# A gated delta-rule scan and the stage behind it: the order of the key loads, of the PSUM ring and of three engines' work

## What was changed

In the scan, SyncE issues a chunk's key load at the head of its turn, ahead of the loads of the decay rows and of the normed inputs. In the ring, the two fills of the keys (`kc`) move from the first and second place of a step to the fourth and fifth, while TensorE still fills them first; the first gate's fill stands, and runs, ahead of the query transposes. GpSimd's masking of the decays waits for `kb`. VectorE takes over the emptying of `Y` from ScalarE. The matmuls of `O` that don't need `u` all stand ahead of those that do. ScalarE's three sums over pieces of the FFN weights each move to an earlier place in the step. In the pipeline, VectorE forms `x3` ahead of the head sums, and ScalarE empties the transposed `x2` ahead of the squares.

```diff
-                  ... "Y": "act", "E": "act", "G": "act"}
+                  ... "Y": "dve", "E": "act", "G": "act"}
...
-        f = [("kc", a, i) for i in (0, 1)] + [("E", a, i) for i in range(4)] if pre else []
+        f = [("E", a, 0), ("E", a, 1), ("E", a, 2), ("kc", a, 0), ("kc", a, 1), ("E", a, 3)] if pre else []
         f += level(0)
+        f += [("G", a, 0)] if pre else []
         f += [("qt", l)] if lev else []
-        f += [("G", a, 0)] if pre else []
         f += level(1)
...  ps_sync
         for s in range(-3, NT):
             r, l, a, d = s, s + 1, s + 2, s + 3
+            if 0 <= a < NT:
+                ...
+                if a >= 2:
+                    Y.wait_ge(*pe("kc", a - 2, 1))
+                Y.dma_start(out=kr0_t[b], in_=s_k[:, :, cs]).then_inc(*ld_k0[b].done(a))
             if 0 <= d < NT:
                 ...
                 if d >= 2:
                     Y.wait_ge(*pe("G", d - 2, 3))
                 Y.dma_start(out=xnb_t[b], in_=s_xn[:, d, :, :]).then_inc(*ld_xn[b].done(d))
-            if 0 <= a < NT:
-                ...
-                if a >= 2:
-                    Y.wait_ge(*pe("kc", a - 2, 1))
-                Y.dma_start(out=kr0_t[b], in_=s_k[:, :, cs]).then_inc(*ld_k0[b].done(a))
...  ps_pool
                 G.wait_ge(*ac("e", a))
+                G.wait_ge(*ve("kb", a))
...  ps_tensor
                 level(l, 0)
+            if pre:
+                gate(a, 0)
+            if lev:
                 T_.wait_ge(*ld_q0[l % 2](l))
                 ...
                 mm.then_inc(*pe.done("qt", l))
-            if pre:
-                gate(a, 0)
-            if lev:
                 level(l, 1)
...
-                T_.wait_ge(*ac("out", "Y", r, 1))
+                T_.wait_ge(*ve("out", "Y", r, 1))
...
                 for i in range(4):
-                    T_.wait_ge(*ac("out", "U", r, i))
                     bank_free(T_, "O", r, i)
                     ...
+                for i in range(4):
+                    T_.wait_ge(*ac("out", "U", r, i))
                     for q in range(4):
                         hh = 4 * i + q
                         mm = T_.matmul(bank("O", r, i)[:, hs(q, 128)], bt_t[:, hs(hh, 128)], u_t[:, hs(hh, 128)],
...  ps_act
                 S.activation(sq_t, bankb("qt", l), AF.Square).then_inc(*ac.done("out", "qt", l))
+            if rec:
+                sums(s, 0)
             if pre:
                 silu(a, 0)
...
                 level(l, 4)
             if rec:
-                sums(s, 0)
+                sums(s, 1)
             if pre:
                 silu(a, 2)
             if rec:
                 ...
-                sums(s, 1)
+                sums(s, 2)
             if pre:
                 silu(a, 3)
...
-            if lev:
-                pf3 = pf_t.rearrange("p (h t) -> p h t", h=16)
-                for x in (0, 1):
-                    S.wait_ge(*pe("Y", l, x))
-                    S.activation(pf3[0:64, 8 * x:8 * x + 8, 64:128], ...).then_inc(*ac.done("out", "Y", l, x))
-            if rec:
-                sums(s, 2)
...  ps_vector, behind the copies of X and ahead of P0
+                for x in (0, 1):
+                    V.wait_ge(*pe("Y", l, x))
+                    V.tensor_copy(pf3[0:64, 8 * x:8 * x + 8, 64:128], ...).then_inc(*ve.done("out", "Y", l, x))
...  cc_act
             if C:
                 rstd_3(c)
+            if B:
+                x2f_out(b)
             if a + 1 < NT:
                 squares(a + 1)
-            if B:
-                x2f_out(b)
...  cc_vector
                 V.tensor_tensor(vst_t, two("V", d), bvb_t, OP.add).then_inc(*ve.done("out", "V", d))
-            if a + 1 < NT:
-                head_sums(a + 1)
             if C:
                 ...
                 V.tensor_scalar(x3_t[c % 2], r3_t, mv3_t[:, 0:1], rs3_t,
                                 OP.subtract, OP.mult).then_inc(*ve.done("x3", c))
+            if a + 1 < NT:
+                head_sums(a + 1)
```

More of the change, by code:

```diff
@@ L565, in program @@
                   "khT": "act", "kbT": "act", "U": "act", "KK": "dve", "O": "act", "KU": "dve", "QK": "dve",
-                  "PT": "act", "X": "dve", "N0": "act", "N21": "act", "Y": "act", "E": "act", "G": "act"}
+                  "PT": "act", "X": "dve", "N0": "act", "N21": "act", "Y": "dve", "E": "act", "G": "act"}
     LEVEL = (("L.M", "L.N"), ("L.M", "L.N", "L.P"), ("L.M", "L.N", "L.P"), ("L.M", "L.N", "L.P"),
@@ L633, in ps_sync @@
             r, l, a, d = s, s + 1, s + 2, s + 3
+            if 0 <= a < NT:
+                b = a % 2
+                cs = slice(a * CC, (a + 1) * CC)
+                if a >= 2:
+                    Y.wait_ge(*pe("kc", a - 2, 1))
+                Y.dma_start(out=kr0_t[b], in_=s_k[:, :, cs]).then_inc(*ld_k0[b].done(a))
             if 0 <= d < NT:
@@ L644, in ps_sync @@
                 Y.dma_start(out=xnb_t[b], in_=s_xn[:, d, :, :]).then_inc(*ld_xn[b].done(d))
-            if 0 <= a < NT:
-                b = a % 2
-                cs = slice(a * CC, (a + 1) * CC)
-                if a >= 2:
-                    Y.wait_ge(*pe("kc", a - 2, 1))
-                Y.dma_start(out=kr0_t[b], in_=s_k[:, :, cs]).then_inc(*ld_k0[b].done(a))
             if 0 <= l < NT:
@@ L1022, in ps_act @@
                 S.activation(n21_t[64:128, :], bankb("N21", a)[64:128, :], AF.Copy).then_inc(*ac.done("out", "N21", a))
-            if lev:
-                pf3 = pf_t.rearrange("p (h t) -> p h t", h=16)
-                for x in (0, 1):
-                    S.wait_ge(*pe("Y", l, x))
-                    S.activation(pf3[0:64, 8 * x:8 * x + 8, 64:128], bank("Y", l, x)[0:64, :].rearrange("p (h t) -> p h t", h=8),
-                                 AF.Copy).then_inc(*ac.done("out", "Y", l, x))
-            if rec:
-                sums(s, 2)
     def ps_vector(V):
@@ L1132, in ps_vector @@
                     V.tensor_copy(x_t[0:64, x * 512:(x + 1) * 512], bank("X", l, x)[0:64, :]).then_inc(*ve.done("out", "X", l, x))
+                for x in (0, 1):
+                    V.wait_ge(*pe("Y", l, x))
+                    V.tensor_copy(pf3[0:64, 8 * x:8 * x + 8, 64:128], bank("Y", l, x)[0:64, :].rearrange("p (h t) -> p h t", h=8)
+                                  ).then_inc(*ve.done("out", "Y", l, x))
             if pre:
```

## The program it belongs to

```python
q, k, v = conv_silu(x @ q_w.T), conv_silu(x @ k_w.T), conv_silu(x @ v_w.T)   # 16 heads, 64 / 64 / 128
beta, g = sigmoid(x @ b_w.T), -exp(A_log) * softplus(x @ a_w.T + dt_bias)
k = k - mean(k); q, k = l2norm(q) * DK ** -0.5, l2norm(k)
def step(S, inp):
    qt, kt, vt, bt, gt = inp
    S = S * jnp.exp(gt)[..., None, None]
    v_new = (vt - jnp.einsum('bhk,bhkv->bhv', kt, S)) * bt[..., None]
    S = S + jnp.einsum('bhk,bhv->bhkv', kt, v_new)
    return S, jnp.einsum('bhk,bhkv->bhv', qt, S)
o = rmsnorm(scan(step)) * silu(x @ g_w.T) @ o_proj_w.T @ out_proj_w.T
x = layernorm(x + o)
x = layernorm(x + ternary_ffn(hadamard(x)))                     # 1024 -> 1024
x = layernorm(x + local_attention(x))                           # window of 257
x = layernorm(x + down(silu(gate(x)) * up(x)))                  # ternary, 1024 -> 4096 -> 1024
```

## The kernel as it stood

| | us |
|---|---|
| median of 3 executions | 2523.65 |
| lowest and highest | 2507.64, 2544.08 |
| the profiled execution, its own time | 2502.94 |
| its span on the slowest core (core 5) | 2501.4 |
| busy in that span: TensorE, VectorE, ScalarE, GpSimd | 2084.9, 1478.7, 1442.3, 315.2 |

### Its profile

How to read it: one execution, slowest core, us unless ns; L and a number is a source line. 1 busy time by engine, 2 the same in 40 slices (tenths; PEclk the granted TensorE clock), 3 DMA queues, 4 the chain that set the end, 5 groups by cost and what they waited for, 6 DMA issues and landing times.

```text
span 2501.4 us, 58063 instructions; the slowest of 8 cores (2474.5 to 2501.4 us)
## 1 busy us (share of the span) xinstructions
PE 2084.9 (83%) x22280; PEld 1233.9 (49%) x22280; DVE 1478.7 (59%) x1893; ACT 1442.3 (58%) x1917; POOL 315.2 (13%) x200
## 2 busy tenths in 40 slices
PE   2699946888887887867789999977899999999997
PEld 2344414555555665654566666653444444444443
DVE  2489975666766776745555555544555555555552
ACT  5567755777777777856677777752333333333331
POOL 0000002322421313211122222111000000000000
PEclk9999968788788888868999999988999999999998
DMA  7941123456555446396676666675122122122121
GB/s 173 190 139 73 71 81 82 129 150 174 139 147 157 125 141 180 108 257 217 211 238 213 211 215 215 201 251 190 34 70 58 43 68 60 43 64 55 26 51 34
DMA packets 223546, 330.26 MB, mean 132 GB/s; under 512 B 146992, under 2 KB 160688, under 8 KB 215216
## 3 DMA queue, kind: packets, MB, share of 16 engines
q1 hardware_dynamic: 202736, 212.18, 29.0%
q0 software_dynamic: 13632, 64.04, 10.4%
q10 hardware_dynamic: 6912, 50.33, 6.2%
HBM read 260.17 MB, written 84.21 MB: 138 GB/s over the span
## 4 chain that ended last, share of the span: by engine, by line
PE 52%; DVE 21%; issue 10%; DMA 8%; ACT 7%; SPq 2%; DVEq 0%; ACTq 0%; POOL 0%; POOLq 0%
PE banks L2121 9%; PE banks L2108 8%; DVE cv_sb L479 8%; PE banks L745 6%; PE banks L769 6%; PE banks L1416 6%; DMA zone_sb<-s_k 3%; PE banks L1475 2%; DMA xt_sb<-xtok 2%; PE banks L1505 2%; DMA s_q<-post_sb 1%; PE banks L1430 1%; ACT g_sb L2199 1%; PE banks L754 1%; DVE var_sb L1747 1%
## 5 line engine op out<-in xcount | busy, mean ns | idle before, releaser
L2108 PE MATMUL banks<-gw_sb,xqT_sb 128*128 128x512 fp8e4 x1024 | 243.3, 381 | 18.8 <-ACT g_sb L2199 17.7
L2108 PE MATMUL banks<-wgu_sb,xqT_sb 128*128 128x512 fp8e4 x1024 | 241.9, 379 | 0.0
L479 DVE SCALAR_TENSOR_TENSOR cv_sb<-pre_sb,convs_sb,cv_sb 128x2048 f32<-128x2048 f32 x96 | 225.7, 2351 | 22.7 <-ACT cv_sb L381 13.0
L2288 DVE SCALAR_TENSOR_TENSOR zone_sb<-banks,xs_sb,g_sb 128x512 bf16<-128x512 f32 x128 | 94.6, 748 | 190.0 <-ACT g_sb L2199 81.5
L2199 ACT ACTIVATE g_sb<-banks,xs_sb 128x512 bf16<-128x512 f32 x128 | 84.8, 686 | 181.1 <-PE banks L2108 139.3
L694 POOL TENSOR_TENSOR zone_sb<-e_sb,c_strict_sb 128x2048 f32<-128x2048 f32 x16 | 72.1, 4507 | 781.0 <-ACT e_sb L966 781.0
L2108 PEld LDWEIGHTS banks<-gw_sb,xqT_sb 128*128 128x128 bf16 x1024 | 97.9, 98 | 138.9 <-issue 29.5
L2108 PEld LDWEIGHTS banks<-wgu_sb,xqT_sb 128*128 128x128 bf16 x1024 | 100.3, 98 | 120.9 <-issue 0.3
L769 PE MATMUL banks<-gw_sb,zone_sb 128*128 128x512 bf16 x512 | 154.8, 458 | 5.3 <-DVE vb_sb L1097 5.1
L1050 DVE TENSOR_TENSOR pl_sb<-pl_sb,banks 128x512 bf16<-128x512 bf16 x128 | 84.7, 681 | 80.8 <-PE banks L745 80.2
L2121 PE MATMUL banks<-wm_sb,hT_sb 128*128 128x512 fp8e4 x512 | 118.5, 386 | 7.6 <-DMA hT_sb<-zone_sb 7.6
(11 more groups left out here) (287 smaller groups left out, 4370.8 us busy)
## 6 DMA issues: line engine op xcount, KB each, us to landing
wf_sb<-wg ACTq DMA_DIRECT2D x16, 1024.0 KB, 6.4
wf_sb<-wu ACTq DMA_DIRECT2D x16, 1024.0 KB, 6.6
wf_sb<-wd ACTq DMA_DIRECT2D x16, 1024.0 KB, 7.1
wr_sb<-wg SPq DMA_DIRECT2D x32, 512.0 KB, 4.7
wr_sb<-wu SPq DMA_DIRECT2D x32, 512.0 KB, 5.1
wr_sb<-wd SPq DMA_DIRECT2D x32, 512.0 KB, 4.9
xt_sb<-xtok SPq DMA_DIRECT2D x16, 512.0 KB, 6.8
s_v<-post_sb SPq DMA_DIRECT2D x16, 512.0 KB, 2.6
```

Source lines behind the costliest of these rows:

```text
L479: V.scalar_tensor_tensor(cv, pre[:, i:i + T], convs_t[:, jj * 4 + i:jj * 4 + i + 1], cv, OP.mult, OP.add).then_inc(*ve.done("cv", jj))
L2108: mm = T_.matmul(pb[bank], xqT_t[c % 2][:, k * 128:(k + 1) * 128], t[:, o:o + 512], start=(k == 0), stop=(k == NCH - 1))
```

## Forecast, written ahead of the run

The prediction took TensorE's ordered stream to bound both stages. Gains of 36 + 25 + 24 + 25 = 110 us, off 2523.65, gave about 2414 us; it predicted 2415 us, 2365 to 2465 in 8 of 10 cases.

## Timing with the edit

Change in run time: -2.8%.

| | before | after |
|---|---|---|
| median, us | 2516.2 (2507.64 to 2544.08, 4 executions) | 2443.91 (2440.36 to 2444.88, 4 executions) |
| the profiled execution, its own time | 2502.94 | 2444.88 |
| its span | 2501.4 (core 5) | 2443.3 (core 0) |

The ratio is 0.9723 with a 95% interval of 0.9687 to 0.9759: 2.8% faster.

The account below looks back on a forecast made before the run.

Parts of the forecast that it names:

- The keys' load: Scan, start of each step: keys loaded a step ahead, so 13 of 14 key waits go, 36 us gained.
- The smaller moves: Y emptied by VectorE, the weight sums' new places and the order of O: counted as nothing.
- The ring: Scan, level 0: key fills moved to fourth and fifth place remove most of 31.8 us of bank waits, 25 us gained.
- The clock: Scan, head of each step: TensorE's clock of 0.50 recovers once the stops go; half of 48 us counted, 24 us.
- The pipeline: Pipeline: x3 formed ahead of the head sums cuts TensorE's 32.5 us wait; 25 us gained, the rest becoming quantizer waits.
- The way to the other side: Scan: weight sum ahead of the first gate's silu awaits its load, holding ScalarE: 140 us lost, about 2554 us.

## Review

### Why the range held and the sum was too large

The main cause of the 2.8% is, in the scan, the early load of the keys with ScalarE cleared to follow it, and in the pipeline that TensorE no longer waits for x3. The scan went from 762.0 to 727.5 us and the pipeline from 547.6 to 523.1 (medians of the cores). With the key load alone put back the scan took 758.5 us, so that without it only 3.5 of the scan's 34.5 us are left; by itself, in the kernel before, it takes 21 us off the scan, and with ScalarE relieved beside it 42.5.

The prediction said faster, 2415 us in 2365 to 2465; 2443.9 was measured. Its sum was 110 us: 86 from waits that go, 24 from TensorE's clock. Of the 59 us that came off the two stages 28 are time in which TensorE no longer stands, and 30 are the same matmuls in less busy time, at a higher granted clock. So the waits were sized three times too large, because most of what was taken away came back as waits on ScalarE and, in the pipeline, on the quantizer's chain; the clock gave a little more than counted, some 12 us of it in the pipeline, where the sum had none. That the range held owes something to this.

**The keys' load, 36 us: right in the changed kernel, wrong as a term by itself.** The sum took the wait for the keys, less its entry into the stage, as time gained. The wait fell from 71.5 to 34.3 us, and what is left is this entry, as said. (35.6 us was that of the profiled core; on the seven others the same waits held 15 to 28 us.) But with this load moved alone the kernel gained only some 20 us: the keys' matmuls ran earlier, and ScalarE, which still emptied Y and formed a weight sum ahead of the keys' squares, did not follow; level 0 then waited 53.2 us instead of 31.8 for the keys' banks. TensorE stood as long as before, 156.4 us for 157.3; the gain was 18.7 us less busy time.

**The smaller moves, "nothing": wrong in both directions.** Y on VectorE and the sums earlier in the step clear ScalarE at the step's head. With them beside the early load the scan fell from 740.9 to 719.5 us, ring and gate unchanged; some 6 us of this came at the scan's end, where the last sum is ready earlier. But the place that the first sum got, ahead of the first gate's silu, cost time again.

**The ring, 25 us: the step that failed.** The prediction said that the keys' banks, moved to the fourth and fifth place, "are wanted again only by the query transposes and level 1, behind a whole gate". That is so, and the 31.8 us of bank waits did vanish. What it left out is what the moved fills hold up in their turn. With the gate ahead of the transposes, the first KS matmuls (the keys times the state), eight places on, take the gate's bank. Its silu stands on ScalarE behind the square of the later transposes, a sum of 2.1 us and a table load of 1.28 us, and TensorE waited 43.0 us there, in 14 waits. Level 0, which now takes the decays' banks instead of the keys', and the gate waited 14.2 us more. With the ring and the gate put back in their old order the bank waits returned (36.0 us), the KS wait shrank to 3.2 us, and the scan took 710.9 us, 12 to 17 less than with the new order. So the term was not a gain of 25 us, which would have made that kernel 1% slower, and by the scan's medians it was a loss of 12 to 17. That it was a loss isn't shown by whole executions: their ratios, 0.9697 and 0.9723, overlap in their intervals. With the sum alone moved behind level 1 the KS wait fell to 20.0 us and the scan to 712.8 us: the sum is about half of that wait.

**The clock, 24 us: right in size, not shown in its reason.** The prediction expected the clock back because the stops go. TensorE's busy time in the scan fell by 20.6 us for the same matmuls on the profiled cores, by 18.6 in the medians. But with the key load moved alone it fell by 18.7 us though TensorE stood as long as before, so less standing in sum isn't the reason; what is stays open. The standing time of the scan, which was to fall by 61, fell by 14.5 because of the new waits.

**The pipeline, 25 us: right in the number, half of it by another way.** The stage lost 24.5 us, and the kernels that kept its old order took 546.7 to 548.6 us in it. The wait for x3 fell from 32.5 to 7.0 us. The prediction let the rest of it, some 7.5 us, turn into a wait in the quantizer's chain; 21.9 us did, in 13 steps, for xq, whose scaling on ScalarE stands behind the ternary pieces of the next layer's weights. So TensorE stood only 12.6 us less, and the other half, 11.7 us, is its busy time, at a granted clock of 0.96 to 0.97 instead of 0.94 to 0.95, which the sum didn't have. The stage's two edits were not tried apart. By the step shown after the change the earlier emptying of x2 is worth little: x2 was ready at 1293.8 and wanted at 1295.4, and behind the 2 us of squares it would have come about 0.3 us late (an estimate from the rows of that step).

**The way to the other side**, a sum ahead of the silu that holds ScalarE and level 1, was the right place with the wrong price: the KS matmuls waited 3.1 us a step, about half of it for this sum, where 10 us a step were feared. The sum did its own work and hardly waited for its load: between 420 and 1040 us ScalarE stood 1.4 us in all for the loads of the sums.

Left open: the single worth of O's order and of GpSimd's wait for `kb`. Together they may stand for the step from 719.5 us (load and relief) to 710.9 (all of the scan's edits but the ring), some 9 us, measured on two chips and one profiled execution each. Neither was tried alone.

### What to carry to other kernels

A load that comes too late is worth its wait only if the next engine in the chain is free when the data lands: look at what stands ahead of it there before adding the wait to the sum. In a ring of buffers a moved fill frees one successor and binds another, so follow both, to the engine that empties the buffer and to what that engine does just before. Two waits that lie in a row on different engines are not two terms; price them as one path. And split what a stage gained into time in which the engine no longer stands and time in which it works faster: here they were about equal, though the edits were aimed at the first.

### What was not expected of the hardware

`kb` (the normed keys times beta), the same VectorE instruction in both kernels, took 5201 ns before and 1226 ns after, where GpSimd's 4.5 us masking waits for it; before, the two overlapped. Group lines of the scan, before and then after (mean ns in the last but one column):

```profile
L1077 DVE TENSOR_TENSOR kb_sb<-kh_sb,beta_sb 128x1024 bf16<-128x1024 bf16 x13 | 67.6, 5201 | 1.4
```

```profile
L1073 DVE TENSOR_TENSOR kb_sb<-kh_sb,beta_sb 128x1024 bf16<-128x1024 bf16 x13 | 15.9, 1226 | 1.4
```

Before, in the step from 711.9 us, the masking ran from 722.88 to 727.39 and `kb` from 723.27 to 728.47, 1.1 us behind it. The 51.7 us that VectorE got back over 13 steps were mostly not on the path: the two edits left open above, this one among them, stand for some 9 us. The Trainium skill, page "SBUF — State Buffer", section "Who interferes with whom", states that a VectorE instruction with two inputs in SBUF contends with a GpSimd instruction that reads SBUF. The same section of the Trainium skill calls the port pair that the two engines share an exclusive lock. This trace agrees: `kb` has two inputs in SBUF, began 0.39 us behind the masking and ended 1.08 us behind it, close to the 1.23 us that it takes alone.
